# Spreading two scan inputs over 16 states by DMA instead of by matmul, in a state-space scan followed by a mixture of experts

**Profile.** How to read it: one execution, slowest core, us unless ns; L and a number is a source line. 1 busy time by engine, 2 the same in 40 slices (tenths; PEclk the granted TensorE clock), 3 DMA queues, 4 the chain that set the end, 5 groups by cost and what they waited for, 6 DMA issues and landing times. The chain is left out here.

```text
span 691.8 us, 8385 instructions
## 1 busy us (share of the span) xinstructions
PE 546.3 (79%) x2318; PEld 372.1 (54%) x2318; DVE 442.0 (64%) x673; ACT 263.1 (38%) x439; POOL 312.7 (45%) x260
## 2 busy tenths in 40 slices
PE   5275674487888787798796979999999999999920
PEld 1122221134555345556354657878888888888820
DVE  0698993778995858897999867873333333333304
ACT  4437436343334633331542444542222222232203
POOL 0165870883683663585654851502323323223223
PEclk8577568589899869999998999999999999999985
DMA  3679999050010054031001134252333333333236
GB/s 101 152 266 297 235 262 288 12 117 6 16 39 9 31 127 178 15 106 62 32 0 38 62 117 182 83 183 36 51 55 54 49 53 54 52 49 48 31 56 209
DMA packets 50443, 65.93 MB, mean 95 GB/s; under 512 B 8800, under 2 KB 41824, under 8 KB 49248
## 3 DMA queue, kind: packets, MB, share of 16 engines
q1 hardware_dynamic: 43248, 56.05, 28.6%
q0 software_dynamic: 7152, 9.34, 8.4%
HBM read 26.29 MB, written 30.70 MB: 82 GB/s over the span
## 5 line engine op out<-in xcount | busy, mean ns | idle before, releaser
L1183 POOL TENSOR_TENSOR hc<-h,bc 128x512 f32<-128x512 f32 x128 | 169.1, 1326 | 168.0 <-DVE h L836 145.1
L836 DVE TENSOR_TENSOR_SCAN h<-bank,bx 128x512 f32<-128x512 f32 x128 | 155.0, 1212 | 15.6 <-POOL hc L1183 12.3
L725 ACT ACTIVATE bank<-bank,aneg 128x512 f32<-128x512 f32 x128 | 84.5, 663 | 199.0 <-PE bank L453 198.5
L1200 POOL DMA_INDIRECT acc_rows<-ob,lst x39 | 60.4, 1548 | 163.3 <-ACT ob L781 153.6
L580 PE MATMUL bank<-w,xbT 128*128 x468 | 117.2, 399 | 1.7 <-DVE xbT L1067 1.0
L828 DVE TENSOR_TENSOR bx<-bank,bc 128x512 f32<-128x512 f32 x128 | 87.7, 687 | 43.5 <-PE bank L453 38.0
L453 PE MATMUL bank<-hl_delta,sel 128*128 128x512 f32 x128 | 70.8, 553 | 54.9 <-DVE h L836 54.6
L580 PEld LDWEIGHTS bank<-w,xbT 128*128 128x128 f32 x468 | 85.0, 188 | 18.6 <-issue 2.2
L453 PEld LDWEIGHTS bank<-hl_delta,sel 128*128 128x128 f32 x128 | 28.5, 223 | 101.7 <-DVE h L836 89.1
L600 PE MATMUL bank<-w,aT 128*128 x312 | 73.8, 379 | 1.7 <-DVE aT L1083 1.7
L1077 DVE TENSOR_TENSOR ab<-bank,sg 128x512 f32<-128x512 f32 x39 | 26.9, 691 | 74.7 <-PE bank L580 71.3
(11 more groups left out here) (142 smaller groups left out, 638.7 us busy)
## 6 DMA issues: line engine op xcount, KB each, us to landing
slots<-empty SPq DMA_DIRECT2D x1, 8385.0 KB, 35.8
slots<-empty SPq DMA_DIRECT2D x1, 8256.0 KB, 39.0
w<-in_w SPq DMA_DIRECT2D x6, 1024.0 KB, 7.0
xb<-slots SPq DMA_DIRECT2D x39, 128.0 KB, 2.1
w_raw<-in_w SPq DMA_DIRECT2D x8, 512.0 KB, 4.9
xT<-in_xT SPq DMA_DIRECT2D x4, 512.0 KB, 4.8
wg_raw<-in_wgu SPq DMA_DIRECT2D x1, 2048.0 KB, 9.8
w<-in_w SPq DMA_DIRECT2D x1, 2048.0 KB, 10.4
```

The source lines that it names most:

```text
L725: act_(da[n % 2][:, :], da[n % 2][:, :], ACT.Exp, scale=aneg[:, n:n + 1]).then_inc(decay_ready, 1)
L836: nc.vector.tensor_tensor_scan(out=h[:, n % 4, :], data0=da[n % 2][:, :], data1=bx[:, n % 2, :], initial=0.0, op0=ALU.mult, op1=ALU.add).t ...
L1183: po.tensor_tensor(out=hc[:, n % 8, :], in0=h[:, n % 4, :], in1=bc[:, b % 2, 1, :], op=ALU.mult).then_inc(hc_ready, 1)
L1200: po.indirect_dma_start(out=acc_d, in_=ob[:, i % 2, :], in_offset=None, compute_op=ALU.add, out_offset=bass.IndirectOffsetOnAxis(ap=lst[:, ...
```

**Old kernel.**

| What | us |
|---|---|
| Median of 3 runs (lowest, highest) | 696.87 (692.42, 704.38) |
| The profiled execution: its own time / its span | 693.61 / 691.8 |
| First scan starts / last scan starts | 30.3 / 400.8 |
| Window 25 to 110: VectorE, TensorE, GpSimd busy | 74.0, 58.4, 49.3 of 85 |
| Window 110 to 210: VectorE, TensorE, GpSimd busy | 79.2, 69.1, 64.1 of 100 |
| Window 210 to 310: VectorE, TensorE, GpSimd busy | 80.3, 80.9, 58.0 of 100 |
| Window 310 to 410: VectorE, TensorE, GpSimd busy | 85.9, 79.3, 61.3 of 100 |
| Window 410 to 440: TensorE busy | 29.3 of 30 |
| Granted TensorE clock in these five windows (share of full speed) | 0.69, 0.85, 0.86, 0.91, 1.00 |
| Share of the DMA engines' time, GB/s moved in the first two windows | 0.97, 260 / 0.25, 64 |

**Computes.**

```python
xp = x @ W_x.T                                  # 64 + 16 + 16 columns
delta = softplus(xp[..., :64] @ W_dt.T + b_dt)
B_proj, C_proj = xp[..., 64:80], xp[..., 80:96]
A_bar = exp(delta[..., None] * -exp(A_log))     # (b, l, 256, 16)
Bx = delta[..., None] * B_proj[:, :, None, :] * x[..., None]
h = A_bar[:, t] * h + Bx[:, t]                  # for every t of 512
y = sum(h * C_proj, over states) + x * D
x = layernorm(x + y)
logits = x @ router_w                           # top 2 of 8, softmax of the two
shared = (silu(x @ w_gate) * (x @ w_up)) @ w_down     # 1024 wide
combined = sum of score * ((silu(g) * u) @ w2[e]), g, u = split(x @ w1[e])
out = layernorm(x + combined + shared)
```

**Change tried.** The rows of delta and delta*x are stored to DRAM, and each group of four steps (a quad) is loaded with all of its 16 copies by one DMA for each of the two, 1 MB, into a ring of three buffers. ScalarE reads the decay's input there and writes to one of three PSUM banks; VectorE multiplies a whole quad by B, which stays in a PSUM bank of its own, in place, with one instruction (the very first quad step by step). The expansions, the hi and lo halves and their moves are gone. The odd gate products of batches 0 to 2 go from VectorE to GpSimd. The lists are no longer filled beforehand: once the counts are known, one block of 128 empty entries is written behind each expert's entries. The loads of expert weights are ordered anew around this.

```diff
-REGION = T
+REGION = T + P
...
-             4: ["turn0", "turn1", "down1.1"], 5: ["down1.2"], 6: ["down1.3"], 10: ["B"], 11: ["back0", "back1"],
+             4: ["turn0", "turn1", "down1.1"], 5: ["down1.2"], 6: ["down1.3"], 11: ["back0", "back1"],
...
-             27: ["u6"], 28: ["g7"], 29: ["u7"], 30: ["down0.0"], 31: ["down0.1"]}
-SCALAR_AT = {1: ["dp"], 2: ["z0"], 3: ["z1"], 4: ["log"], 8: ["hi0"], 9: ["turn0", "turn1"], 10: ["hi1"], 11: ["B"],
+             27: ["u6"], 28: ["g7"], 29: ["u7", "B"], 30: ["down0.0"], 31: ["down0.1"]}
+SCALAR_AT = {1: ["dp"], 2: ["z0"], 3: ["z1"], 4: ["log"], 9: ["turn0", "turn1"],
              12: ["back0", "back1"], 13: ["twin"], 15: ["logits", "g0"], 16: ["C"], 17: ["g1"], 19: ["g2"], 20: ["ex"], 21: ["g3"],
              23: ["g4"], 25: ["g5"], 27: ["g6"], 29: ["g7"]}
 VECTOR_AT = {3: ["down0"], 4: ["turn0", "turn1"], 6: ["delta"], 7: ["down1"], 8: ["dx"], 12: ["back0", "back1"],
              16: ["u0"], 17: ["tokens", "first"], 18: ["u1", "second"], 20: ["u2", "ex"], 21: ["ranks", "rows"],
              22: ["u3"], 24: ["u4"], 26: ["u5"], 28: ["u6"], 30: ["u7"]}
-POOL_AT = {5: ["rstd"], 10: ["lo0"], 12: ["lo1"], 17: ["g0"], 19: ["tok"], 21: ["g2"], 22: ["scatter0"],
-           23: ["scatter1"], 24: ["scatter2"], 25: ["g4"], 26: ["scatter3"], 27: ["scatter4"], 28: ["scatter5"],
-           29: ["g6", "scatter6"], 30: ["scatter7"]}
-
-TENSOR_0 = {10: ["dp"], 11: ["z0", "z1"], 17: ["B"], 20: ["C"]}
-SCALAR_0 = {10: ["dp"], 11: ["z0", "z1"], 15: ["log"], 18: ["B", "hi0"], 20: ["hi1"], 21: ["C"]}
+POOL_AT = {5: ["rstd"], 17: ["g0"], 19: ["tok", "g1"], 21: ["g2"], 22: ["scatter0"], 23: ["scatter1", "g3"],
+           24: ["scatter2"], 25: ["g4", "scatter3"], 26: ["scatter4"], 27: ["g5"], 28: ["scatter5"],
+           29: ["g6", "scatter6"], 30: ["scatter7"], 31: ["g7"]}
+
+TENSOR_0 = {10: ["dp"], 11: ["z0", "z1"], 20: ["C"], 29: ["B"]}
+SCALAR_0 = {10: ["dp"], 11: ["z0", "z1"], 15: ["log"], 21: ["C"]}
...
-        da, dxp, yp, work = bank[0:2], bank[2:4], bank[4], bank[5:8]
-        shared_banks = [*work, *da, *dxp]
+        da, b_p, yp, work = bank[0:3], bank[3], bank[4], bank[5:8]
+        shared_banks = [*work, *da, b_p]
...
+    dd_d = nc.dram_tensor("delta_rows", [NB, 2, DT, 4, GC, 4, L], F32).ap()
...
+        wide = [[at(f"wide_delta{k}", [P, 4, L], F32, epoch + 8 * k * KB) for k in range(RING)],
+                [at(f"wide_dx{k}", [P, 4, L], F32, epoch + o * KB) for k, o in enumerate((32, 48, 64))]]
...
+        def wide_is_in(eng, what, k, q):
+
+            if k == 0:
+                eng.wait_ge(first_in[what][q], 16)
+            else:
+                eng.wait_ge(wide_in[what][k % RING], 16 * (k // RING + (1 if k % RING else 0)))
+
+        def kept_with(m):
+
+            return 16 * (1 + DT * m)
...
+                elif name == "B":
+                    drain_of(pe, m, "dp")
+                    if m > 0:
+                        pe.wait_ge(bx_ready, NG * m)
+                    nc.tensor.matmul(b_p[:, :], col("bcsel")[R:XR, 0:P], dps[R:XR, :], start=True,
+                                     stop=True).then_inc(b_ready, 1)
+                    return
...
-            def expand(b, n, what):
-
-                dt, q, k, c, j = geometry(n)
-                ring, done, read = ((da, decay_in, scanned), (dxp, drive_in, bx_ready))[what]
-                if NG * b + n >= 2:
-                    pe.wait_ge(read, NG * b + n - 1)
-                nc.tensor.matmul(ring[n % 2][:, :], sel[:, j, :], hl[what][b % 2][:, c, :],
-                                 start=True, stop=True).then_inc(done, 1)
...
-                    if n == 0 and b == 0:
-                        pe.wait_ge(first["moved"], 128)
-                    if n == (NG // DT - 1 if b == 0 else 0):
-                        pe.wait_ge(moved, 128 * (b + 1))
-                    if n == 0:
-                        expand(b, 0, 1)
-                    expand(b, n, 0)
-                    if n + 1 < NG:
-                        expand(b, n + 1, 1)
...
-                        se.wait_ge(lo_ready, DT * m)
+                        for k in kept:
+                            se.wait_ge(k, kept_with(m - 1))
...
-                        if m == 0:
-                            se.wait_ge(padded, 16 * 2)
...
-                    se.wait_ge(decay_in, NG * b + n + 1)
-                    act_(da[n % 2][:, :], da[n % 2][:, :], ACT.Exp,
+                    k, q = (NG * b + n) // 4, n % 4
+                    wide_is_in(se, 0, k, q)
+                    if NG * b + n >= 3:
+                        se.wait_ge(scanned, NG * b + n - 2)
+                    act_(da[(NG * b + n) % 3][:, :], wide[0][k % RING][:, q, :], ACT.Exp,
                          scale=aneg[:, n:n + 1]).then_inc(decay_ready, 1)
...
-            def drive(b, n):
-
-                ve_.wait_ge(drive_in, NG * b + n + 1)
-                if n == 0:
-                    drain_of(ve_, b, "B")
-                if NG * b + n >= 2:
-                    ve_.wait_ge(scanned, NG * b + n - 1)
-                tt(out=bx[:, n % 2, :], in0=dxp[n % 2][:, :], in1=bc[:, b % 2, 0, :], op=ALU.mult).then_inc(bx_ready, 1)
+            def drive(k):
+
+                b = k // NQ
+                ve_.wait_ge(b_ready, b + 1)
+                for q in range(4) if k == 0 else (None,):
+                    wide_is_in(ve_, 1, k, q)
+                    at_ = wide[1][k % RING][:, :, :] if q is None else wide[1][0][:, q:q + 1, :]
+                    wide_b = b_p[:, :].unsqueeze(1).to_broadcast([P, 4 if q is None else 1, L])
+                    tt(out=at_, in0=at_, in1=wide_b, op=ALU.mult).then_inc(bx_ready, 4 if q is None else 1)
+                    if q is not None:
+                        scan(0, q)
 
             def scan(b, n):
 
@@ -833,7 +817,8 @@
                 ve_.wait_ge(bx_ready, NG * b + n + 1)
                 if NG * b + n >= 4:
                     ve_.wait_ge(hc_ready, NG * b + n - 3)
-                nc.vector.tensor_tensor_scan(out=h[:, n % 4, :], data0=da[n % 2][:, :], data1=bx[:, n % 2, :],
+                nc.vector.tensor_tensor_scan(out=h[:, n % 4, :], data0=da[(NG * b + n) % 3][:, :],
+                                             data1=wide[1][(NG * b + n) // 4 % RING][:, n % 4, :],
                                              initial=0.0, op0=ALU.mult, op1=ALU.add).then_inc(scanned, 1)
 
...
-                    if i % 2 and m < LAST:
-                        gate(m, i)
...
-                for i in range(2):
-                    ve_.wait_ge((first["hi"], hi_ready)[dt], i + 1)
-                    if i:
-                        ve_.wait_ge((first["dx"], dx_ready)[dt], 1)
-                    tt(out=lo[i][:, dt, :], in0=(rel, lnt)[i][:, dt, :], in1=hi[i][:, dt, :].bitcast(F32),
-                       op=ALU.subtract).then_inc((first["lo"], lo_ready)[dt], 1)
...
-                    if n == 0:
-                        drive(b, 0)
-                    if n + 1 < NG:
-                        drive(b, n + 1)
-                    scan(b, n)
+                    if n % 4 == 0:
+                        drive((NG * b + n) // 4)
+                    if b > 0 or n > 3:
+                        scan(b, n)
...
+            nc.vector.tensor_copy(pads[:, :], offs[0:1, NB * TT, :]).then_inc(pads_ready, 1)
...
-            def prep(m, name):
-                i = int(name[2])
-                po.wait_ge(hi_ready, DT * m + i + 1)
-                po.wait_ge(moved, 128 * m)
-                alone(po)
-                po.tensor_tensor(out=lo[i][:, :, :], in0=(rel, lnt)[i][:, :, :], in1=hi[i][:, :, :].bitcast(F32),
-                                 op=ALU.subtract).then_inc(lo_ready, 1)
...
-                    po.wait_ge(padded, 16 * 2)
...
+            def keep(m, what, half=None):
+
+                src = (rel, lnt)[what]
+                if half == 0:
+                    sp.wait_ge((first["delta"], first["dx"])[what], 1)
+                else:
+                    sp.wait_ge((delta_ready, dx_ready)[what], m + 1)
+                for dt in range(DT) if half is None else (half,):
+                    done = first_kept[what] if half == 0 else kept[what]
+                    sp.dma_start(dd_d[m, what, dt].rearrange("k c q l -> q (k c) l"), src[:, dt, :]).then_inc(done, 16)
+
+            def load_wide(k, what):
+
+                b, c = divmod(k, NQ)
+                rows = dd_d[b, what, c // 4, c % 4]
+                if b == 0 and c < 4:
+                    sp.wait_ge(first_kept[what], 16)
+                else:
+                    sp.wait_ge(kept[what], kept_with(b))
+                if k == 0:
+                    for q in range(4):
+                        sp.dma_start(wide[what][0][:, q, :], rows[:, q, :].unsqueeze(0).to_broadcast([NS, GC, L])
+                                     ).then_inc(first_in[what][q], 16)
+                    return
+                if k >= RING:
+                    sp.wait_ge((decay_ready, scanned)[what], 4 * (k - RING + 1))
```

(143 more changed lines are left out.)

45 lines of the change are left out of this document (9 added, 36 removed).

**Predicted.** VectorE's pace over 128 scan steps was taken as the bound: 280 us of work, with waits 318 us for the batches, 54 us less; 2 us added for pads and weights. Written as 697 - 54 - 2, rounded to 640 us, range 612 to 674.

**Effect.** Run time went up by 2.4%.

The changed kernel takes 710.15 us (median of 4 runs, 708.28 to 711.61) against 694.64 us for the kernel before (4 runs). The ratio is 1.024, with a 95% interval of 1.018 to 1.030: the change makes the kernel slower by 15.5 us, where 640 us had been predicted.

A forecast was written before the change was run, and what follows sets the result against it.

The forecast's parts named there:

- predicted at 66: Batch 0 of the scans: put at 66 us, beside about 84 us for each of batches 1 to 3.
- the loads would hide behind three buffers: Spread loads, two of 1 MB per quad: 7 to 8 us under about 10 us of computing, latency hidden.
- its strongest rival: Scans: repeated reads at 2 MB in 10.4 us, sharing engines; 712 us with pads, over 2% slower; chance of slower 0.05.
- moving the odd gate products: Batches' gates: twelve gate products, 18.1 us, leave VectorE; GpSimd takes 8 gates at about 1.3 us in steps 17 to 31.
- the 84 us of each of batches 1 to 3: Scans: about 84 us per batch, as GpSimd's load nears VectorE's and ScalarE's gate half waits for the gate two before.
- The tail was predicted to lose 2 us: Eight small pads and later expert weights, where TensorE works without a gap: 2 us added.
- the drive of 2048 elements: VectorE's drive per quad: about 2.2 us against 2.75 us, 16 us saved over 32 quads.
- VectorE's work: Scan stretch: 280 us of VectorE work after the change, from about 314 us; saves 92 us if nothing waits.
- the gain in batches 1 to 3: Scans of batches 1 to 3: about 84 us each, within four batches of 318 us, 54 us less than before.
- the expert stage stays as it is: Expert stage behind the scans: no change in its time.

**Why the prediction was wrong.**

The kernel takes 710 us and not 640 because of its loads in batch 0, above all: that batch takes 100.6 us, was predicted at 66 and had been 71, and VectorE waits 31.9 us in it for the loads of quads 1 to 3. This one batch eats the whole gain of batches 1 to 3. With distinct rows of an input read in place of repeated ones, and with the large loads of x and weights issued later, batch 0 takes 70.7 us and the kernel 674.0 us, 36 us less than the changed one and 3% less than the kernel before. That kernel shows the cause and is no repair: its scan does not work on the real data. No kernel with the right output was faster than the one before. The steps, one by one:

- That the loads would hide behind three buffers, at 3.4 us per MB, was the step that failed; it had 7 to 8 us of loads for each quad (the loads of four steps) under about 10 us of computing. It took the rate from weight loads, where the 128 rows of a load are all different. The spread loads read 8 rows 16 times each, and a packet of 8 KB then takes a median of 591 ns and not 309. Reading 128 different rows instead, with all else kept, brought 309 ns and 689.2 us; reading 8 rows of the same input 16 times brought 589 ns and 709.9 us. At 229 to 235 GB/s two loads of 1 MB need about 9 us, 4.5 us per MB, as much as the 8 to 10 us that a quad takes to compute, and batch 0 also has 4.5 MB of x and weights. The prediction did name repeated reads as its strongest rival, with 11.5 to 12 us per quad, 370 to 385 us of scans and 712 us in all, and gave a slower kernel 5%. The total (710.15) and the scans (371.2 us) came out there, in part by luck: the loads of a quad take 9 us and not 10.4, batches 1 to 3 still gained 30 us, and the rest of the loss came from steps that the rival does not have. What a repeated source would do to the rate had no measurement behind it on either side.
- Nobody had asked when the load of quad 3 is issued, either. The prediction counted bytes and not the order of one in-order program: SyncE stood 29 us in a chain of three loads of x, 0.5 MB each, that each waited for the one before, and then put 3 MB of weights ahead of quad 3. From 55 to 66 us the DMA engines were busy only 0.36 of the time, while the buffers of quad 3 had been free since 41 us; then VectorE waited 21.9 us. With the rows distinct, moving the loads of x and weights to later places saved 15.2 us. With the rows repeated, a similar move brought nothing: the kernel took 721.8 us, batch 0 91.4 us, and batch 1 111.6 us, because TensorE waited 25.5 us for an x that was now issued too late. The Trainium skill says on "DMA: Bandwidth & Descriptors", under "Queues, rings and completion order", that each DMA engine takes up a ring's descriptors in their order. The trace agrees: the first load of x, issued behind 4 MB of spread loads and what was left of quad 0's, took 24.6 us to land, and the next two, with nothing large ahead of them, 4.1 and 5.3 us.
- That moving the odd gate products (the last step of silu(g)*u) from VectorE to GpSimd would pay was wrong in sign. The prediction itself said that ScalarE waits for the gate product two before, but allowed for it only inside the 84 us of each of batches 1 to 3 (252; measured 271). With these gate products back on VectorE the kernel took 694.8 us, 15.4 us less; in the profiled executions 13.1 us lie behind batch 0, where the gate products are, and the rest is not theirs (batch 0 also differs by 3 us between two kernels that are the same up to its end). In batches 1 to 3 the gain is 4.7 us: ScalarE waited 55.2 us for GpSimd's products with the change and 18.0 us without, its exponentials came late, and VectorE waited 24.9 us for them and 5.1 without, about what the products cost it. The other 8.4 us lie in the tail, the stretch from the last scan to the experts, because GpSimd left the scans late.
- The tail was predicted to lose 2 us and lost 11.2. Moving one store ahead of 4 MB of weights took 5.9 us off it (the kernel took 703.7 us), moving the gates back took 8.4 us off; the two together already account for it. No run was made on the pads behind the counts.
- The first scan starts 4.0 us later. No run was made on it. In the timeline the rows of quad 0 go to DRAM and come back where they went from buffer to buffer.
- What was right: the drive of 2048 elements (2.27 us, predicted 2.2), roughly VectorE's work (290 us in the four windows against 314, where 280 was predicted, so 24 of the 34 us), the direction and much of the size of the gain in batches 1 to 3 (30 us of the 49 predicted), and that the expert stage stays as it is (232.2 and 232.3 us).

The four effects were measured one at a time or in one pair, each from medians of 2 to 10 runs: 20.7 us for the repeated rows, 15.2 us for the late issue, 15.4 us for the gates, 6.5 us for the store. Their sum, 58 us, would bring the kernel to 652 us; no kernel with all of them was run, and they need not add. The largest was measured with an edit that changes the output, and so was the second: the real data has 8 rows for each load, and no run wrote its 16 copies to DRAM first.

What stays open is why repeated rows are slow. It may be that all 16 engines ask for the same 64 KB at the same time; no run varied that alone.

**What to carry to other kernels.**

A transfer's rate is a matter of its source pattern as well as of its size: take it from a row with the same pattern, or measure that one transfer before a kernel is rebuilt around it. When matmuls are replaced by loads, write down at which moment the in-order program of the queue can issue each load, and what stands ahead of it there; a ring of buffers hides nothing that isn't issued. And work moved to an idle engine has to be judged by who waits for its result: GpSimd was busy 45% of the time, and the other half of the gate products on it still cost about 13 us, 8 of them behind the loop in which they run.

**What the runs showed of the hardware.**

- Loads that read 8 rows of 8 KB 16 times each: a median of 591 ns per packet, 235 GB/s in a window where the engines are busy 0.99 of the time. Loads of 128 different rows: 309 ns, and 341 GB/s in a window with a share of 0.86 that also holds loads of x and weights. It does not matter whether the rows were just written by the kernel (591 ns) or are an input (589 ns).
- TensorE's granted clock was lower where it had less work: 0.54 of full speed in batch 0 of the changed kernel, close to the lower level of 1.2 GHz, where it was busy 23 of 101 us, and 0.67 before, where it was busy 48 of 71 us. In batches 1 and 2 it was 0.74 and 0.81 against 0.85 and 0.87. But the little work is not the whole of it: with the gate products back on VectorE, which changes nothing in batch 0, the clock was 1.00 from 34 to 58 us with 2.3 us of TensorE's work in it, and in the changed kernel 0.50 with 1.9 us in the same window. What decides between the two levels there stays open.
- A gate product of 128 x 512 with both operands in SBUF costs VectorE 1.5 us before the change (18.1 us for 12) and 1.7 us with the gates back (20.6 us for 12), more than the 1.3 us that GpSimd takes, though VectorE multiplies the same shape with one operand in PSUM in 0.69 us.
